# Reordering instructions inside the software-pipelined turn of an attention and expert-FFN kernel

### What does this kernel compute?

```python
q = _layernorm(x) @ Wq + bq
k, v = split(ctx @ Wkv + bkv)
scores = einsum('bhqd,bhkd->bhqk', q, k) * scale - slopes * abs(rel)
out = (softmax(scores) @ v).transpose(...).reshape(B, Nq, E)
x = x + out @ Wo + bo
xn = _layernorm(x)
topk_scores, topk_idx = top_k(softmax(xn @ Wg + bg), 2)      # normalised to sum 1
for e in range(8):
    output += (gelu(xn @ W1[e] + b1[e]) @ W2[e] + b2[e]) * combine_w[..., e:e + 1]
x = x + output
```

### What was edited?

It moves instructions in the `turn` functions of three engines and adds or removes none. On PE, the four transposes of the attention output (`o_sb`) come ahead of the two of `xn2`, and the fourth score group comes ahead of the two transposes of `o32`. On DVE, the residual and its `bn_stats` come ahead of one `split_w_lo`, and `bn_aggr` ahead of the last row maxima. On POOL, `rstd2` comes ahead of `weights_of`.

```diff
@@ gpsimd turn
                 if f1 is not None:
                     rstd1(f1)
+                if b1 is not None:
+                    rstd2(b1)
                 if b2 is not None:
                     weights_of(b2, b2 % 2)
-                if b1 is not None:
-                    rstd2(b1)
@@ vector turn
                 if sc is not None:
                     maxima(sc, 4)
-                for u in units[0:1] if i < NT else []:
-                    split_w_lo(u)
                 if b1 is not None:
                     dve.wait_ge(s.pr_ps, b1 + 1)
                     dve.tensor_tensor(xr[:, b1 % 8, :], misc[:, D:2 * D], xr[:, b1 % 8, :], ALU.add).then_inc(s.x2_d, 1)
                     dve.wait_ge(s.x2_d, b1 + 1)
                     dve.bn_stats(st2[:], xr[:, b1 % 8, :]).then_inc(s.st2_d, 1)
-                if sc is not None:
-                    maxima(sc, 5)
+                for u in units[0:1] if i < NT else []:
+                    split_w_lo(u)
                 if b1 is not None:
                     dve.wait_ge(s.st2_d, b1 + 1)
                     wait(dve, s.xn2_d, b1)
                     dve.bn_aggr(mv2[:], st2[:]).then_inc(s.mv2_d, 1)
+                if sc is not None:
+                    maxima(sc, 5)
@@ tensor turn
                 if f2 is not None and f2 > 0:
                     query(f2)
+                if b1 is not None:
+                    pe.wait_ge(s.oe_d, b1 + 1)
+                    for g in range(4):
+                        last = nc.tensor.transpose(o_ps[...], o_sb[...], ident)
+                    last.then_inc(s.otr_ps, 1)
                 if b2 is not None:
                     pe.wait_ge(s.xn2_d, b2 + 1)
                     wait(pe, s.ohr_d, b2)
                     for c in range(DC):
                         last = nc.tensor.transpose(misc[...], xn2[...], ident)
                     last.then_inc(s.x2T_ps, 1)
-                if b1 is not None:
-                    pe.wait_ge(s.oe_d, b1 + 1)
-                    for g in range(4):
-                        last = nc.tensor.transpose(o_ps[...], o_sb[...], ident)
-                    last.then_inc(s.otr_ps, 1)
                 if mt is not None:
                     transposed(mt, 0)
                 ...
                 if mt is not None:
                     transposed(mt, 1)
+                if sc is not None:
+                    scores(sc, 3)
                 if b1 is not None:
                     pe.wait_ge(s.o_norm, b1 + 1)
                     if b2 is not None:
                         pe.wait_ge(s.lg_d, b2 + 1)
                     ...
                     last.then_inc(s.oT_ps, 1)
-                if sc is not None:
-                    scores(sc, 3)
```

More of the change, by code:

```diff
@@ L1155, in turn @@
                     query(f2)
+                if b1 is not None:
+                    pe.wait_ge(s.oe_d, b1 + 1)
+                    for g in range(4):
+                        last = nc.tensor.transpose(o_ps[:, g * P:(g + 1) * P], o_sb[:, g * P:(g + 1) * P], ident)
+                    last.then_inc(s.otr_ps, 1)
                 if b2 is not None:
@@ L1161, in turn @@
                     last.then_inc(s.x2T_ps, 1)
-                if b1 is not None:
-                    pe.wait_ge(s.oe_d, b1 + 1)
-                    for g in range(4):
-                        last = nc.tensor.transpose(o_ps[:, g * P:(g + 1) * P], o_sb[:, g * P:(g + 1) * P], ident)
-                    last.then_inc(s.otr_ps, 1)
                 if mt is not None:
```

### Where does the old version spend its time?

The page is one execution under the profiler, slowest core; times in us unless marked ns, Lnnn a source line. Parts: engine busy times, 40 slices in busy tenths (PEclk is TensorE's granted clock), DMA queues, the critical chain, the costliest instruction groups (busy, mean ns, idle before and its releaser), DMA issues.

```text
span 481.0 us, 16066 instructions
## 1 busy us (share of the span) xinstructions
PE 409.6 (85%) x5037; PEld 320.3 (67%) x5038; DVE 312.9 (65%) x849; ACT 241.6 (50%) x625; POOL 195.7 (41%) x337
## 2 busy tenths in 40 slices
PE   5485999999999999961798999799979997999980
PEld 4364766666677778741686877587767876777760
DVE  6266899999898766655264666466646664666550
ACT  2243777777767555732352544355435543544430
POOL 3101368878787755776021222222222222222231
PEclk9697999999999999985698999999999999999996
DMA  7446676876767643433212231222312221232210
GB/s 261 109 123 199 214 236 207 244 197 195 218 188 211 184 117 113 135 133 133 68 34 35 42 55 37 33 44 40 52 27 44 48 47 26 46 53 29 23 14 1
DMA packets 53976, 50.70 MB, mean 105 GB/s; under 512 B 24352, under 2 KB 47904, under 8 KB 53792
## 3 DMA queue, kind: packets, MB, share of 16 engines
q1 hardware_dynamic: 46104, 41.05, 29.6%
q0 software_dynamic: 7152, 8.47, 10.2%
q10 hardware_dynamic: 672, 0.55, 0.4%
HBM read 33.73 MB, written 17.50 MB: 106 GB/s over the span
## 4 chain that ended last, share of the span: by engine, by line
PE 47%; issue 3%; DMA 1%; DVE 1%; POOL 1%; SPq 0%; DVEq 0%; POOLq 0%
PE ps L1017 45%; PE ps L1235 2%; DMA xlist<-rows,pos 1%; DMA area<-xlist 0%; POOL out L608 0%; POOL xlist L577 0%; DVE area L975 0%; SPq L498 0%; SPq L502 0%; DVE o L992 0%; DVE xn L995 0%; DVE xn L992 0%; DVE o L995 0%; DVE area L973 0%; DVE o L999 0%
## 5 line engine op out<-in xcount | busy, mean ns | idle before, releaser
L1017 PE MATMUL ps<-area,wts 128*128 128x128 f16 (+1 forms) x2896 | 197.0, 244 | 0.0
L1017 PEld LDWEIGHTS ps<-area,wts 128*128 (+1 forms) x2896 | 158.1, 104 | 39.8 <-issue 0.9
L1017 PE MATMUL ps<-wts,area 128*128 x624 | 152.6, 328 | 1.8 <-DVE area L975 1.3
L746 ACT ACTIVATE area<-ps,late 128x128 f32<-128x128 f32 x312 | 89.1, 368 | 113.5 <-PE ps L1017 113.5
L973 DVE TENSOR_SCALAR area<-area 128x512 f16<-128x512 f32 x78 | 33.0, 423 | 76.9 <-ACT area L746 76.9
L608 POOL DMA_INDIRECT out<-o,row_id x20 | 31.5, 1573 | 94.6 <-issue 65.2
L1017 PE MATMUL ps<-area 128*128 128x128 f16 (+3 forms) x832 | 67.0, 235 | 2.1 <-DVE mx L842 2.1
L608 POOL DMA_INDIRECT out<-xn,row_id x19 | 30.0, 1577 | 91.1 <-issue 78.5
L634 ACT ACTIVATE area<-ps 128x512 f32<-128x512 f32 x80 | 47.4, 594 | 26.0 <-PE ps L1017 24.2
L842 DVE TENSOR_REDUCE mx<-ps 128x3 f32<-128x462 f32 (+1 forms) x96 | 53.5, 575 | 9.7 <-PE ps L1017 9.2
L1017 PEld LDWEIGHTS ps<-area 128*128 128x128 f16 (+1 forms) x832 | 51.9, 103 | 11.2 <-issue 3.3
(11 more groups left out here) (124 smaller groups left out, 430.8 us busy)
## 6 DMA issues: line engine op xcount, KB each, us to landing
stage<-in_w SPq DMA_DIRECT2D x32, 512.0 KB, 4.5
area<-xlist SPq DMA_DIRECT2D x39, 130.0 KB, 2.0
area<-qd SPq DMA_DIRECT2D x16, 256.0 KB, 3.5
qd<-wts SPq DMA_DIRECT2D x48, 64.0 KB, 2.7
area<-in_x SPq DMA_DIRECT2D x16, 128.0 KB, 4.9
out<-area SPq DMA_DIRECT2D x16, 128.0 KB
xlist<-pad_rows SPq DMA_DIRECT2D x11, 130.0 KB, 3.0
area<-in_b SPq DMA_DIRECT2D x1, 1024.0 KB, 5.8
```

Of the source, the lines that this page charges most:

```text
L746: last = nc.scalar.activation(h32[par][:, c * P:(c + 1) * P], h_ps[par][m][:, f * P:(f + 1) * P], ACT.Gelu_apprx_tanh, bias=b1T[:, ds(e * ...
L1017: return nc.tensor.matmul(out_, lhsT, rhs, start=start, stop=stop, skip_group_check=skip)
```

### What were the times without the change?

| what | value |
| --- | --- |
| median of 3 runs | 483.67 us (483.06 to 489.26) |
| the profiled execution's own time | 483.24 us |
| its span in the trace | 481.0 us |
| PE busy in the span | 409.6 us (85%) |
| DVE busy | 312.9 us (65%) |
| ACT busy | 241.6 us (50%) |
| POOL busy | 195.7 us (41%) |
| stretch 210:230, PE busy | 4.3 us |
| stretch 230:481 (mostly the experts), PE busy | 225.98 us |

### What was predicted before the run?

PE and DVE, both nearly full in the attention turns, were taken as the bound, leaving only PE's idle time to win. 483.7 - 7.6 + 3 gave some 479.1 us; about half the net gave 481.0 us, range 476.5 to 485.5.

### Did it help?

Change in run time: +1.6%.

The changed kernel takes 493.0 us (median of 10 runs, 489.84 to 495.97) against 484.45 us before (10 runs, 483.06 to 489.26). The ratio, taken over fast runs, is 1.0164 with a 95% interval of 1.0124 to 1.0204 (the two medians alone give 1.0177). The change makes the kernel slower; whether by less or more than 2% the interval leaves open. The profiled execution took 492.55 us, its span is 490.5 us.

The account below looks back on a forecast made before the run.

Parts of the forecast that it names:

- The step that failed: On POOL in the attention turns: the earlier rstd2 shifts work, but POOL has slack (30.34 of 40 us busy); counted 0.
- the clock as full throughout: In the attention turns: PE busy 36.37 of 40 us and DVE 36.90, at the full granted clock.
- The two waits aimed at: On PE: 4.0 us for the second norm's output covered, 3.6 us for the residual nearly gone; 7.6 us together.
- The logits: On PE before the logits: less work covers ACT's x2T copy, so 0.1 to 0.3 us wait in 15 turns, about 3 us.
- The other side as foreseen: DVE waits for the projection before its weight rest, 0.3 us later in 16 turns; with 3 us at the logits, about 486 us.
- Half of the net gain: Attention turns: DVE is as full as PE, so part of the gain becomes waits for DVE; about half the net taken, 481.0 us.

Follow-up runs that it names:

- e8: Not a run but a name of code: ACT's exponential of the gate logits, which needs POOL's negated maximum (`small`, L541); no time of its own as a run.

### Why was the prediction wrong?

The prediction was 481.0 us, a small gain; measured were 493.0 us against 484.45 us, 1.64% slower (1.24% to 2.04%). The main cause is the move on POOL, the second norm's reciprocal deviation (`rstd2`) ahead of the gates. With POOL alone put back, the kernel took 484.44 us (ratio 1.0008); with POOL's move alone on the kernel before, it took 501.6 us (ratio 1.0374).

**The step that failed.** The prediction said that the earlier `rstd2` shifts POOL work, that POOL has slack (busy 30.34 of 40 us), and counted 0. Slack as a share of busy time says how much work an engine can take, not when its results are needed. The move puts an operation that waits for another engine ahead of work that did not have to wait: POOL's wait for the statistics rose from 4.6 to 20.6 us in the stretch 60:205, and the gates, the two scatters, the low half of the rows and the negated maximum all stand behind it in program order. The negated maximum of the gate logits holds ACT's exponential of them (`e8`; wait 14.9 us, not in the list before), and behind `e8` in ACT's order stand two of the five exponentials of the turn, for which PE then stood 7.5 us in four pieces of 1.78 to 2.11 us.

**How much slack there was.** One turn of each trace, from the end of the statistics (`bn_aggr`, mv) to the end of the negated maximum (small<-m). Before:

```profile
100.79 0.17 DVE L902 BATCH_NORM_AGGREGATE mv<-st 128x2 f32<-128x6 f32 x1
...
105.30 0.69 POOL L570 TENSOR_TENSOR rows<-xn,rows 128x256 f16<-128x256 f32 x1
...
106.06 0.25 POOL L541 TENSOR_SCALAR small<-m 128x1 f32<-128x1 f32 x1
...
106.76 0.29 ACT L683 ACTIVATE e<-m,small 128x8 f32<-128x8 f32 x1
```

Changed:

```profile
89.56 0.18 DVE L900 BATCH_NORM_AGGREGATE mv<-st 128x2 f32<-128x6 f32 x1
...
95.70 1.41 DVE L826 SCALAR_TENSOR_TENSOR wts<-stage,wts 128x1024 f16<-128x1024 f32 x1
...
95.97 1.66 POOL L570 TENSOR_TENSOR rows<-xn,rows 128x256 f16<-128x256 f32 x1
...
97.71 0.24 POOL L541 TENSOR_SCALAR small<-m 128x1 f32<-128x1 f32 x1
...
97.99 0.30 ACT L683 ACTIVATE e<-m,small 128x8 f32<-128x8 f32 x1 [2.53 <-POOL small L541]
```

Before it is 5.35 us, and ACT comes to it 0.45 us after it is there (0.06 to 1.05 us in the eight turns). Changed it is 8.21 us, 2.86 us longer, and ACT waits 2.53 us. The gates, which ran before the statistics were there, are now behind them; the scatter starts 0.78 us after the last gate instead of 0.18 us after `rstd2`; and the low half of the rows (L570), pushed beside DVE's weight rest (L826), takes 1.66 us instead of 0.69 us. In four of the eight turns of the changed kernel it takes 1.64 to 1.66 us, and these are the four in which ACT waits over 2.5 us; in the other four it takes 0.67 to 0.69 us, and ACT waits 0.71 us once. The slower operation goes with the long turns; it was not tested by itself.

The 0.6 us at the scatter alone is hardly more than this slack. With `rstd2` only ahead of the last gate, which brings the 0.6 us and hardly the wait, the stretch from the statistics to the negated maximum took 5.8 us, ACT used the maximum as soon as it was there, and the kernel took 484.69 us (ratio 1.0011). With the negated maximum computed before the low half of the rows, which shortens what ACT waits for and leaves POOL the same work, the changed kernel took 486.9 us (ratio 1.0051). That 0.5% remains: PE there waits 5.6 us for the first norm's output, which is late through POOL as well.

**The half that no wait shows.** In the same eight turns PE was idle 3.86 us more and busy 4.17 us more. Around the ends of three of its four long waits for ACT (99.86, 122.42 and 144.74) the mean granted clock of a stretch of 4 us was 0.57 to 0.60, that is, most of it at the lower of the two levels, 1.2 instead of 2.4 GHz. The columns are as above, the clock stands behind POOL's busy time:

```profile
100.00:104.00 4.00, 4.00 (x47) 3.07 (x43) 2.82 (x10) 2.70 (x5) 3.08 (x10) 0.57 0.41 128
124.00:128.00 4.00, 4.00 (x21) 3.73 (x21) 2.75 (x9) 1.25 (x3) 2.83 (x9) 0.57 0.56 133
144.00:148.00 4.00, 3.26 (x41) 2.25 (x42) 2.32 (x7) 3.00 (x7) 3.44 (x9) 0.60 0.43 131
```

The matmuls of one query projection took 1.91 us there instead of 1.16 us:

```profile
125.18 1.91 PE L1017 MATMUL ps<-wts 128*128 128x128 f32 x8
...
135.59 1.16 PE L1017 MATMUL ps<-wts 128*128 128x128 f32 x8
```

The Trainium skill, in "TensorE: Matmul & The Clock Gate", section "What's actually happening", says that the clock is either 1.2 or 2.4 GHz and follows how busy the engine has been; the trace agrees, as 1.91 us against 1.16 us is what part of that work at half speed gives. The prediction took the clock as full throughout, and without these waits it is: 1.00 in the eight turns of the run with the negated maximum first, with PE's busy time back at 75.76 us, and 1.00 with POOL put back.

**The two waits aimed at: gone, but not won.** The prediction gave PE's waits for the second norm's output (`xn2`) and for the residual 7.6 us, to be nearly all won. In the changed kernel the wait for `xn2` fell from 4.0 to 1.7 us, and that for the residual from 3.6 us to none that the list shows; the output's transposes, which were to cover it with work whose data is there, themselves waited 1.4 us for ACT's copy. POOL's delay hid this. But it isn't the only reason that no gain came. With POOL put back, the wait for the residual was gone too, PE's wait for `xn2` was 6.7 us, and the kernel was no faster than before (ratio 1.0008). With PE's two moves alone `xn2` cost 0.7 us and the residual 4.9 us. So even without POOL's move the counted gain did not come: with DVE's moves the wait went from the residual to `xn2`.

**The logits: right in kind and near in size.** With less work between the transposes of `xn2` and the logits, the prediction gave PE a wait for ACT's copy of 0.1 to 0.3 us in each of 15 turns, about 3 us. The load ahead of the logits waited 2.5 us in nine turns, at most 0.3 us. PE's two moves alone gave 483.07 us, ratio 0.9965 (0.9932 to 0.9998): net about 0.35%, 1.7 us.

**The other side as foreseen: there, but not the cause of the loss.** The strongest way to slower was to be DVE's wait for the projection ahead of the weight rest, 486 us. That order is still there with POOL put back (ratio 1.0008), and so is the wait: DVE stood 6.4 us for the projection in the stretch 60:205, and not before. Since PE's moves alone gain 0.35%, DVE's may cost about as much. In times that is a difference of two runs whose intervals overlap; DVE's moves were not run alone, and their cost stays open.

**The sums.** Half of the net gain of 4.6 us from 483.7 us is 481.4 us, not 481.0 us, and the terms of the way to slower (7.6 us won, 3 us and 16 times 0.3 us lost) add up to 483.9 us, not 486 us. Neither slip matters for the outcome.

**What fell of the explanation.** I first held that the loss feeds itself through ACT's weight half, DVE's weight rest and the statistics behind it. With the statistics taken ahead of the weight rest, the kernel still took 494.29 us (ratio 1.0227). POOL's wait for them fell to 11.4 us, but its busy time in eight turns rose from 65.50 to 69.27 us, as `rstd2` in every other turn now ran beside the weight rest and took 1.08 us instead of 0.19 us, and the low half of the rows still took 1.65 to 1.69 us in four turns. So how the long and short turns come to alternate is not settled; that most of the delay goes POOL to ACT to PE is.

### What carries over to other kernels?

Before an operation is moved ahead on an in-order engine, ask what it waits for, and then list all that now stands behind that wait, with its consumers on other engines: that POOL was busy 76% of the time did not tell it. An early result helps only if someone waits for it; work whose inputs are there should stand ahead of an operation whose input comes late in the turn. Try the parts of a bundled reorder one by one: here one part cost 3.7% alone, and one gained 0.35%. And look whether a wait that is gone at one place has come back at another.

### What did the hardware show that was not expected?

- The first indirect scatter of a turn starts 0.78 us after the engine is free when the last gate, for which it waits, stands just ahead, and 0.18 us when `rstd2`, for which it need not wait, stands between (0.96 and 0.36 us in the first turn). The rows of the kernel before, with `rstd2` between:

```profile
142.81 0.56 POOL L536 TENSOR_TENSOR rs<-rs,c 128x1 f32<-128x1 f32 x1
143.56 1.10 POOL L577 DMA_INDIRECT xlist<-rows,pos  x1 [0.18 <-issue]
```

and of the changed kernel, with the gate just ahead:

```profile
103.44 0.19 POOL L566 TENSOR_TENSOR rows<-small,rows 128x1 f32<-128x1 f32 x1
104.42 1.11 POOL L577 DMA_INDIRECT xlist<-rows,pos  x1 [0.78 <-issue]
```

- Small operations of POOL that overlap DVE's weight rest (L826, 1.19 to 1.23 us, two inputs in SBUF) lasted about until it ended: with the statistics ahead of the weight rest, `rstd2`'s first took 1.08 us instead of 0.19 us; in the changed kernel the last of `rstd1` took 1.28 us beside the weight rest and 0.27 us outside it. The Trainium skill, in "GPSIMD Engine Reference", section "1. Specifications", says that POOL shares its SBUF interfaces with VectorE and contends with instructions that have two SBUF inputs; these rows agree.
- In the changed kernel PE's clock fell to the lower level after single waits of 1.78 to 1.79 us in an engine otherwise nearly full (three times), and not after one of 2.11 us. With POOL's move alone and with the statistics ahead of the weight rest there were eight waits of 1.56 to 1.85 us; the mean clock of a 4 us stretch behind them was 0.57 to 0.67 after five of them and 1.00 after three. What decides it the runs don't show.
